# Inverse softmax sums of the second attention: spread over the rows by DMA from memory, where TensorE spread them by a matmul

## The diff under test

The inverses of heads 0 to 11 no longer pass TensorE. Their sums are laid out as 48 rows of 128 and inverted by one reciprocal; one DMA stores them to memory, and three DMAs read them back, each head's row of 512 repeated over 32 rows. VectorE then multiplies from that copy. The four last heads keep their matmul, in a bank outside the ring.

```diff
 # order in the ring of banks
-    out += [f"B{k}" for k in range(KT)] if last else ["nV0", "nV1", "B0", "nV2", "B1", "nV3", "B2", "nV4", "B3"]
+    out += [] if last else [f"nV{t}" for t in range(TT + 1)]
...
 # SyncE
+                    def inverses(inv):
+                        wait_apart(sp, (r_ready, at(0, b, 2, 1)))
+                        sp.dma_start(inv_rows.rearrange("h (t n) -> (h t) n", t=TT), s_early).then_inc(inv_stored, 16)
...   waits for inv_stored, and in the loop for all low parts (the copy lies in their tile)
+                        for k in range(G - 1):
+                            sp.dma_start(inv[:, k, :], inv_rows[k * HG:(k + 1) * HG, :].unsqueeze(1)
+                                         .to_broadcast([HG, HD, S])).then_inc(inv_spread[k], 16)
...
                         sums(HG * c + 2)
                         if ahead:
                             pair(1)
+                    if last:
+                        inverses(inv_rear)
                     sums(H - 1)
+                    if not last:
+                        inverses(inv_body)
...
 # ScalarE, behind the steps in the loop
                         hi(b, "nV0")
                         hi(b, "nV1")
                         o_out(H - 1)
+                        hi(b, "nV2")
                         as_hi_(0)
-                        hi(b, "nV2")
+                        hi(b, "nV3")
                         as_hi_(1)
-                        hi(b, "nV3")
+                        hi(b, "nV4")
                         as_hi_(2)
-                        hi(b, "nV4")
                         as_hi_(3)
...
 # VectorE
-                        part = s_early[:, q * P:(q + 1) * P]
-                        dve.reciprocal(part, part).then_inc(r_ready, 1)
+                        dve.reciprocal(s_early, s_early).then_inc(r_ready, 1)
...
                     def scaled(k):
+                        if k < KT - 1:
+                            inv = inv_rear if last else inv_body
+                            dve.wait_ge(inv_spread[k], at(0, b, 16, 16))
+                            dve.tensor_tensor(oa[:, k, :], oa[:, k, :], inv[:, k, :], ALU.mult).then_inc(o_scaled, 1)
+                            return
...
 # in the last group of the last batch
-                                if 12 <= i < 16:
-                                    inverse(i - 12)
+                                if i == 9:
+                                    inverse()
                                 if i >= 17:
                                     scaled(i - 17)
...
 # behind the steps in the loop
-                        inverse(0)
-                        inverse(1)
+                        inverse()
                         lo(b, "nV0")
-                        inverse(2)
-                        inverse(3)
                         lo(b, "nV1")
                         o_sum(H - 1)
-                        for k in range(2):
-                            scaled(k)
-                            as_lo_(k)
-                            lo(b, f"nV{k + 2}")
+                        lo(b, "nV2")
                         inverse_last()
+                        scaled(0)
+                        as_lo_(0)
+                        lo(b, "nV3")
+                        scaled(1)
+                        as_lo_(1)
+                        lo(b, "nV4")
                         scaled(2)
                         as_lo_(2)
-                        lo(b, "nV4")
                         scaled(3)
                         as_lo_(3)
...
 # TensorE
-                            if last and c == G - 1 and i >= 17:
-                                spread_inverse(i - 17)
...
-                        spread_inverse(0)
-                        project(b, "nV2", 0, 1)
-                        spread_inverse(1)
-                        project(b, "nV3", 0, 1)
-                        spread_inverse(2)
-                        project(b, "nV4", 0, 1)
-                        spread_inverse(3)
+                        for t in range(2, TT + 1):
+                            project(b, f"nV{t}", 0, 1)
+                        spread_last()
                         output(0, range(KT - 1))
```

More of the change, by code:

```diff
@@ L231, in at, with program @@
     return b * per + (base + max(n, 0) + ONE)
-def program(nc, x, ctx, mask_bool, mask_int, w, x1, xm, x2, q_parts, k_parts, out):
+def program(nc, x, ctx, mask_bool, mask_int, w, x1, xm, x2, q_parts, k_parts, inv_rows, out):
     es = ExitStack()
@@ L283, in program @@
         ones = rows_[33:34, :].bitcast(F32)
-        pick = rows_[C:C + EARLY, :].bitcast(F32)
         pick_last = rows_[3 * HD:3 * HD + HG * TT, :].bitcast(F32)
@@ L305, in program @@
         ctok = ct_[0:C, :]
-        s_early = ct_[C:C + EARLY, :]
-        s_last = ct_[3 * HD:3 * HD + HG * TT, 0:P]
+        s_early = ct_[C:C + EARLY * TT, 0:P]
+        s_last = ct_[3 * HD:3 * HD + HG * TT, P:2 * P]
+        inv_body = pf_[:, 0:(G - 1) * S].rearrange("p (k n) -> p k n", k=G - 1)
+        inv_rear = QS[:, 0, 0:G - 1, :].bitcast(F32)
         nm_main, nm_ctx, nm = nm_[:, 0:16], nm_[:, 16:32], nm_[:, 32:48]
@@ L376, in program @@
         r_ready = sem("r_ready")
+        inv_stored = sem("inv_stored")
+        inv_spread = [sem(f"inv_spread{k}") for k in range(G - 1)]
+        o_scaled = sem("o_scaled")
+        b_full = sem("b_full")
         as_hi = sem("as_hi")
@@ L470, in applied, with spread_bank @@
             return (4 * B if L.index else 0) + steps(L) * (q // 2 + 1) - 1 + q % 2
+        def spread_bank(last):
+            return bank[use1("O1", last) % 2 if last else 2]
         passed = sem("passed")
@@ L599, in sums @@
                         row = sg[2 * HD:2 * HD + 1, h % 2, :]
-                        if h < EARLY:
-                            sp.dma_start(s_early[h:h + 1, :], row).then_inc(o_moved[h % 2], 16)
-                        else:
-                            sp.dma_start(s_last[(h - EARLY) * TT:(h - EARLY + 1) * TT, :],
-                                         row.rearrange("o (t n) -> o t n", t=TT)).then_inc(o_moved[h % 2], 16)
+                        rows_of, first = (s_early, 0) if h < EARLY else (s_last, EARLY)
+                        sp.dma_start(rows_of[(h - first) * TT:(h - first + 1) * TT, :],
+                                     row.rearrange("o (t n) -> o t n", t=TT)).then_inc(o_moved[h % 2], 16)
+                    def inverses(inv):
+                        wait_apart(sp, (r_ready, at(0, b, 2, 1)))
+                        sp.dma_start(inv_rows.rearrange("h (t n) -> (h t) n", t=TT), s_early).then_inc(inv_stored, 16)
+                        if last:
+                            wait_apart(sp, (inv_stored, at(0, b, 16, 16)), (s_full, at(0, b, BSTEP, 3 * NSTEP)))
+                        else:
+                            wait_apart(sp, (inv_stored, at(0, b, 16, 16)),
+                                       (p_lo, at(0, b, BSTEP - LO_POOL, BSTEP - LO_POOL)),
+                                       (p_lo_pool, at(0, b, LO_POOL, LO_POOL)))
+                        for k in range(G - 1):
+                            sp.dma_start(inv[:, k, :], inv_rows[k * HG:(k + 1) * HG, :].unsqueeze(1)
+                                         .to_broadcast([HG, HD, S])).then_inc(inv_spread[k], 16)
                     wait_apart(sp, (stored1, at(0, b, 16 * TT, 0)))
@@ L1226, in as_hi_ @@
                             wait_apart(act, (pv_step, at(0, b, BSTEP, BSTEP)))
-                        wait_apart(act, (pb_free, at(0, b, USES, use1(f"B{k}", last) + 1)))
+                        wait_apart(act, (o_scaled, at(0, b, G, k + 1)))
                         act.activation(AS[0][:, :, k, :], oa[:, k, :].rearrange("p (t n) -> p t n", t=TT),
@@ L1398, in _ @@
             dve.wait_ge(ident_ready, 2 + ONE)
-            dve.tensor_copy(pick.rearrange("p (h n) -> p h n", h=H),
-                            ident[C:C + EARLY, C:C + H].unsqueeze(2).to_broadcast([EARLY, H, HD]))
             corner = slice(3 * HD, 3 * HD + HG * TT)
@@ L1644, in o_sum, with inverse @@
                                           sg[0:HD, h % 2, :], ALU.add).then_inc(o_free, 1)
[L1646 to L1650, removed]
-                        part = s_early[:, q * P:(q + 1) * P]
-                        dve.reciprocal(part, part).then_inc(r_ready, 1)
+                    def inverse():
+                        for r in range(2):
+                            dve.wait_ge(o_moved[r], at(0, b, 128, 16 * EARLY // 2))
+                        dve.reciprocal(s_early, s_early).then_inc(r_ready, 1)
                     def inverse_last():
@@ L1659, in scaled @@
                     def scaled(k):
[L1660 to L1664, removed]
+                        if k < KT - 1:
[3 more added lines that the diff above has]
+                            return
+                        dve.wait_ge(o_free, at(0, b, H, H))
+                        dve.wait_ge(b_full, at(0, b, 1, 1))
```

(13 more changed lines are left out.)

## The program it belongs to

```python
h = concatenate([x, latents], axis=1)                       # 576 keys, 512 queries
q, kmat, v = projections of latents-side and h, per head     # heads of width 32
attn = softmax(where(mask, einsum('bkhd,bnhd->bhkn', q, kmat) / DH, -inf))
attn_out = einsum('bhkn,bnhd->bkhd', attn, v) @ out_w + out_b + residual
out = rmsnorm(attn_out, postnorm_w)
out = gelu(out @ mlp_w1 + mlp_b1) @ mlp_w2 + mlp_b2 + residual
```

## Baseline

| what | value |
|---|---|
| median of 3 runs | 1729.59 us (1728.03 to 1732.17) |
| profiled execution: its own time, its span | 1735.5 us, 1733.7 us |
| busy share of the span | PE 92%, PEld 70%, DVE 57%, ACT 40%, POOL 32% |
| chain that ended last, by engine | PE 73%, DVE 12%, issue 6%, ACT 5%, DMA 2% |
| PE busy and granted clock, 880 to 890 us (first seam) | 8.57 of 10 us, 1.00 |
| the same, 1300 to 1306 us (last batch, last group) | 2.59 of 6 us, 0.93 |
| the same, 1306 to 1316 us | 6.62 of 10 us, 0.67 |
| the same, 1316 to 1326 us | 9.28 of 10 us, 0.50 |
| the same, 1326 to 1336 us | 10.00 of 10 us, 0.51 |
| the same, 1336 to 1346 us (last seam) | 7.90 of 10 us, 0.83 |

### One profiled run, no edit

The page is one execution under the profiler, slowest core; times in us unless marked ns, Lnnn a source line. Parts: engine busy times, 40 slices in busy tenths (PEclk is TensorE's granted clock), DMA queues, the critical chain, the costliest instruction groups (busy, mean ns, idle before and its releaser), DMA issues.

```text
span 1733.7 us, 23381 instructions
## 1 busy us (share of the span) xinstructions
PE 1586.6 (92%) x7033; PEld 1210.1 (70%) x7033; DVE 986.3 (57%) x1629; ACT 691.5 (40%) x1275; POOL 547.2 (32%) x543
## 2 busy tenths in 40 slices
PE   4788787889999999799999999999987999999998
PEld 4667676667787878676666667666743777887886
DVE  4665656465333343378867886786887564333332
ACT  3433333333111111268837866883876341111110
POOL 3231235510404060434614443461575402212000
PEclk9888989999999999899999999999986999999999
DMA  5001114500101032533322322332331600000011
GB/s 186 5 31 37 60 31 140 205 26 3 46 0 49 0 99 86 193 102 96 115 83 86 124 74 98 90 119 78 101 91 37 212 12 31 18 20 28 0 49 48
DMA packets 60411, 126.19 MB, mean 73 GB/s; under 512 B 9989, under 2 KB 10378, under 8 KB 60322
## 3 DMA queue, kind: packets, MB, share of 16 engines
q1 hardware_dynamic: 53282, 102.13, 18.1%
q0 software_dynamic: 7040, 23.07, 4.4%
HBM read 90.25 MB, written 34.60 MB: 72 GB/s over the span
## 4 chain that ended last, share of the span: by engine, by line
PE 73%; DVE 12%; issue 6%; ACT 5%; DMA 2%; POOL 1%; SPq 0%; DVEq 0%; ACTq 0%; POOLq 0%
PE bank L2227 19%; PE bank L2239 19%; PE bank L2075 6%; DVE RA L1378 4%; PE bank L2111 3%; PE bank L2125 3%; PE bank L2088 3%; PE bank L2134 3%; PE bank L2126 3%; PE bank L2071 2%; PE bank L1873 2%; PE bank L1897 2%; PE bank L1948 1%; DMA RA<-rows_ 1%; PE bank L1937 1%
## 5 line engine op out<-in xcount | busy, mean ns | idle before, releaser
L2239 PE MATMUL bank<-W,RA 128*128 128x512 f32 x1536 | 379.7, 399 | 6.4 <-DVE RA L1378 6.2
L2227 PE MATMUL bank<-RA,W 128*128 (+1 forms) x1536 | 374.8, 396 | 2.9 <-issue 2.3
L2239 PEld LDWEIGHTS bank<-W,RA 128*128 128x128 f32 x1536 | 287.0, 189 | 79.0 <-DVE RA L1378 11.6
L2227 PEld LDWEIGHTS bank<-RA,W 128*128 128x128 f32 x1536 | 287.1, 188 | 75.1 <-issue 6.1
L928 POOL TENSOR_TENSOR RA<-FA,RA 128x512 fp32r<-128x512 f32 (+1 forms) x160 | 224.0, 1405 | 316.5 <-ACT FA L1197 316.0
L1270 ACT ACTIVATE FA<-bank,cols 128x512 f32<-128x512 f32 x128 | 88.1, 688 | 541.7 <-PE bank L2227 541.7
L1775 DVE CAST RA<-FA 128x512 fp32r<-128x512 f32 x128 | 63.1, 493 | 358.3 <-ACT FA L1270 358.3
L1378 DVE TENSOR_TENSOR RA<-FA,RA 128x512 fp32r<-128x512 f32 (+1 forms) x292 | 241.0, 826 | 8.1 <-ACT RA L1017 2.1
L1196 ACT ACTIVATE RA<-bank 128x512 fp32r<-128x512 f32 (+1 forms) x320 | 191.3, 598 | 109.3 <-PE bank L2111 103.8
L1617 DVE TENSOR_REDUCE FA<-bank 128x1 f32<-128x512 f32 x256 | 172.8, 687 | 65.9 <-PE bank L2088 58.0
L1197 ACT ACTIVATE FA<-bank 128x512 f32<-128x512 f32 (+1 forms) x320 | 190.6, 596 | 0.0
(11 more groups left out here) (158 smaller groups left out, 1830.8 us busy)
## 6 DMA issues: line engine op xcount, KB each, us to landing
RA<-k_parts SPq DMA_DIRECT2D x96, 144.0 KB
FA<-after_layer SPq DMA_DIRECT2D x12, 1024.0 KB, 5.9
RA<-q_parts SPq DMA_DIRECT2D x96, 128.0 KB
k_parts<-FA SPq DMA_DIRECT2D x16, 576.0 KB, 3.0
after_att<-FA SPq DMA_DIRECT2D x32, 256.0 KB, 2.0
q_parts<-FA SPq DMA_DIRECT2D x16, 512.0 KB, 2.6
raw<-in_L_xattn_mlp_w_dram POOLq DMA_DIRECT2D x32, 256.0 KB, 3.5
RA<-after_att SPq DMA_DIRECT2D x10, 512.0 KB, 7.5
```

The lines of the kernel that those rows point to most:

```text
L2227: op = pe.matmul(bank[FC1_BANK[i]][:, :], W[:, slot, a, k, i * P:(i + 1) * P], yT_[:, ds(b * (2 * KT * S) + (d * KT + k) * S, S)], start=( ...
L2239: op = pe.matmul(bank[4 + t][:, :], gs[:, a, i, t * P:(t + 1) * P], W[:, slot + 1, d, i, :], start=(i == 0 and a == 0 and d == 0), stop=(i ...
```

## Forecast, written ahead of the run

The prediction took the new round trip through memory to set when the last low part ends each seam. About 0 to +1.5 us plus 0 to +6 us for the clock in the loop, and +3 us at the end, gave 1734 us, range 1724 to 1745.

## Timing with the edit

New time over old: 1.0096, so slower.

| | before | changed |
|---|---|---|
| median, us (lowest to highest, runs) | 1732.72 (1728.03 to 1736.78, 6) | 1746.74 (1741.73 to 1750.65, 6) |
| ratio to before, 95% interval | | 1.0096 (1.0075 to 1.0118) |
| profiled execution: span, mean granted clock | 1733.7 us, 0.958 | 1748.8 us, 0.949 |
| PE busy | 1586.6 us | 1580.5 us |

The change is slower by 1.0%, 14 us, with 6 us less busy time on TensorE. The comparison's 1732.72 us holds the first three runs of before (1729.59 us) and three more.

A forecast was written before the change was run, and what follows sets the result against it.

The forecast's parts named there:

- Direction: slower, because the matmuls taken off TensorE buy nothing.: Whole kernel: TensorE waits for low parts after its projections, so removed matmuls gain nothing; chance of slower 0.45, faster 0.22.
- The store lands 2.0 us later and the first copy 3.5 us after that.: First loop seam: round trip issued behind head 15's sum, not before 875.8 us; first copy there near 881.4 us.
- four groups of 2.35 us and 1.4 us: Loop seam after the first copy: multiply, high and low part 2.35 us a group; nV3 and nV4 low parts add 1.4.
- 0 to +1 us a seam from the chain.: Loop seams: VectorE and ScalarE alternate after the copy; last low part near 892.2 us against 891.6, 0 to +1 us each.
- The thinner work may bring the half clock, some +2 us a seam.: Loop seams: TensorE's thinner work may halve its clock, some +2 us a seam, 0 to +6 us in the loop.
- Last batch, +1 to +6 us, likeliest +3.: Last batch: VectorE waits for copies at step 17, last values 1 to 2 us later, TensorE longer at half clock.
- Sum: 1734 us, at most 1745.: Whole kernel: loop 0 to +1.5 us plus 0 to +6 for the clock, +3 at the end; range 1724 to 1745.

## Looking back

### Why the prediction was wrong

The main cause, outright, is two costs of about equal size in the loop and a third in the last batch. A seam is here the stretch from the last head sum of a batch to the first of the next, and TensorE ends it only when VectorE has made the last low part of the scaled head outputs.

First, the three copies that bring the inverses back from memory move at 100 GB/s on a quarter of the DMA engines (share 0.26): the first lands 5.1 to 5.5 us after its issue, and in the last batch the next two follow 2.6 us apart each. Second, with the spreading matmuls gone TensorE falls to half clock in every seam (1.98 us of work in 4 us, then a granted clock of 0.51), and with fast copies too (2.10 us of work in 4 us, then 0.63 and 0.52). Third, the last batch waits for the same slow copies.

The change took 1746.74 us and the kernel before 1732.72 us, ratio 1.0096 (1.0075 to 1.0118). With copies of 128 single rows in the loop in place of four rows repeated 32 times (by other numbers, all else as changed) the ratio was 1.0063 (1738.12 us), and the three seams took 7.7 us less. With idle TensorE time filled by matmuls that nobody reads, the clock stayed at 1.00 and the seams took 7.2 us less; the time alone, 1743.28 us, does not tell that from the change. With the same filling and the last batch as before, the ratio was 1.0032 (1735.40 us). With all three undone it was 1.0001 (0.9983 to 1.0019; 1729.20 us).

- *Direction: slower, because the matmuls taken off TensorE buy nothing.* Right. TensorE is busy for 6 us less and the second attention takes 16 us more, from the first head sum to the last add (586.6 to 602.8 us). The end of a seam is set by VectorE and ScalarE in turn, 2.83 us a group with the low parts of the projections between. Even with wide copies, full clock and the old last batch a seam is only 0.5 to 1.1 us shorter than before, where 3.4 us of TensorE's work went.
- *The store lands 2.0 us later and the first copy 3.5 us after that.* This is the first step that failed. The store took 1.4 us, less than said. The copy took 5.1 to 5.5 us, and the first multiplication came 7.5 to 7.9 us after the last head sum where 6.1 were said. The 3.5 us came from a load of the same 256 KB, but a load of distinct rows for 128 partitions; the size was the same and the shape was not. The chain behind it was no part of the miss: from the first multiplication to the end of the last low part 10.2 us passed, where four groups of 2.35 us and 1.4 us make 10.8. The access pattern of these copies has an outer dimension of four heads, and their DMA share was 0.26. With an outer dimension of 16 the share was 1.03 and the rate 278 GB/s, and with 128 single rows the first copy was there in 2.6 us. The Trainium skill, "DMA: Bandwidth & Descriptors", section "Why a DMA increments its semaphore by 16 and not by 1", says that a DMA uses the largest number of engines, up to 16, that divides the slowest dimension of both its sides, hence 4 here; the shares of 0.26 and 1.03 agree.
- *0 to +1 us a seam from the chain.* Mis-sized by that copy: with the clock held at 1.00 by filled seams they were 1.3 to 1.6 us over before, 4.2 us in sum. The sum also took only 0 to +1.5 us for the whole loop, where three seams of 0 to +1 make 0 to +3.
- *The thinner work may bring the half clock, some +2 us a seam.* The price was about right and the weight was not: this is the second step that failed. It entered the range as 0 to +6 us, but the 1734 us leave some 1.4 us for it and the chain together, once +3 us are taken for the last batch. It came in every seam: in the first the granted clock was 1.00 in the 4 us with 1.98 us of work and 0.51 in the next, and filling the idle time gave back 1.5, 3.1 and 2.6 us, 7.2 us in sum. The Trainium skill, "TensorE: Matmul & The Clock Gate", section "What's actually happening", has a gate that halves the clock by how busy the array has been recently; the windows here agree (1.00, then 0.51 behind the 4 us with 1.98 us of work; 1.00 throughout where the idle time was filled).
- *Last batch, +1 to +6 us, likeliest +3.* The mechanism held: VectorE stood 11.5 us before the first copy, with the low parts of the last steps behind it. The first copy came 17.3 us after the sum of head 12 where 16.7 were said. But I let the other two follow at once; they came 2.6 us apart, so the sum of head 15 was 5.2 us later where 1 to 2 us were said. Put back to the old way, the last batch gave 6 to 7 us (1740.72 us, ratio 1.0058). Moving VectorE's multiplications behind those low parts gave nothing (1748.23 us): the third copy came no earlier, 24.1 us after the sum of head 12 in place of 22.5, and all behind it waited. (Another load ran beside the copies there, so that the order alone costs nothing is not shown.)
- *Sum: 1734 us, at most 1745.* The loop was given up to +7.5 us and lost 11.4 in its seams: 4.2 from the chain, where up to 1.5 stood, and 7.2 from the clock, where up to 6 stood. The last batch was given +3, at most +6, and lost 5.7, of which 1.7 us lie within the scatter of its last stretch. The price of a copy accounts for the chain and the last batch, the clock for the rest.

Two attempts to bring the copies forward made clear why their price is hard to escape. Storing each row four times to widen them (share 1.03, 278 GB/s) cost 3.16 us of issue on SyncE and won nothing (1748.65 us). Issuing them ahead of the move of the last head's sums made that move of 2 KB wait 8.5 us behind 768 KB, and the kernel took 1761.75 us.

What stays open: single runs differ by up to 11 us (1735.38 to 1746.26 us for one kernel), and each ratio is known to about 0.002, so the shares of the parts in the whole time hold to about 4 us. The shares inside the seams come from one profiled execution of each kernel. The whole is closed to 3 us by the run with all three undone, but with copies that carry other numbers. A kernel that widens the copies without more stores and keeps the reference's numbers was not tried.

### What to carry to other kernels

Price a DMA by its own access pattern, not by another of the same size: here four rows repeated over 128 partitions ran at a share of 0.26 and 100 GB/s, and sixteen at 1.03 and 278 GB/s. Work taken off an engine that has to wait for another's chain buys little (0.5 to 1.1 us a seam of 3.4 here), and on TensorE the idle time that it leaves can cost the full clock of the work behind it (7.2 us in three seams). Before a round trip through memory is put on a path, ask also what small move is queued behind it.

### What the runs showed of the hardware

- TensorE's clock fell to half behind 4 us with 1.98 us of work in the changed kernel and behind 4 us with 2.10 us of work in the one with copies of a weight's rows. It stayed at 1.00 where 4.57 of 5 us were filled, and in the kernel before with 3.39 to 3.65 of 4 us.
- Copies of 256 KB into 128 partitions ran at a DMA share of 0.26 and 100 GB/s with four rows repeated 32 times, and at 1.03 and 278 GB/s with sixteen rows repeated 8 times.
- A 2 KB move behind three such copies of four repeated rows (768 KB) landed 8.5 us after its issue.
- A store of 24 KB took 0.34 us to issue as 48 rows of 128, and 0.75 us (median; 0.73 to 0.81) for each of four in the form with three dimensions on the memory side.
- One reciprocal of 48x128 took 0.95 us, as long as one of 12x128 (0.94 us): four became one for the price of one.
